# One-hot comparisons read PSUM, and layer 0's reciprocal, products and scan share one PSUM bank

## What was changed

- A copy of the row 0 to 127 is put in PSUM as f32 (`iota_p`), and the one-hot comparisons of the histogram and of the sort read it there, as `tensor_tensor` in place of `scalar_tensor_tensor` with the bf16 copy in SBUF.
- In `edges01` the tiles r, t and m in SBUF, each doubly buffered, give way to one PSUM bank without a second buffer (`mish_p`): the exponential of ScalarE writes it, two products work in it in place, and the scan reads it. The exponential waits for the scan of the unit before. To free the bank, the two `flat` buffers of layer 1 share one, and the transposes into it wait for both scans of the unit before.
- ScalarE's `front1` (the copy of layer 1's attributes and the mask of fresh segments) moves to just behind `index`; on VectorE `layer1` moves to the head of the step.

```diff
+        iota_p = sort.enter_context(nc.psum_tensor("iota_p", [P, 512], F32))[:, 0:P]
...
+                    dve.tensor_copy(iota_p, iota)
...
-                                dve.scalar_tensor_tensor(hot_lane[:, un.s * 2 + j, 0:TPC - 1], bcast_mid(iota_b[:, :], TPC - 1), 0.0,
+                                dve.tensor_tensor(hot_lane[:, un.s * 2 + j, 0:TPC - 1], bcast_mid(iota_p, TPC - 1),
                                                   bcast_last(lane[0][:, bass.ds(at, TPC - 1)], P),
-                                                  ALU.add, ALU.is_equal).then_inc(lanes, 1)
+                                                  ALU.is_equal).then_inc(lanes, 1)
...
-                            dve.scalar_tensor_tensor(hot_lane[:, ch.s], bcast_mid(iota_b[:, :], TPC), 0.0,
-                                              bcast_last(lane[0][:, cols], P), ALU.add, ALU.is_equal).then_inc(hot_made, 1)
+                            dve.tensor_tensor(hot_lane[:, ch.s], bcast_mid(iota_p, TPC),
+                                              bcast_last(lane[0][:, cols], P), ALU.is_equal).then_inc(hot_made, 1)
...
-                            dve.scalar_tensor_tensor(dlane[:, ch.s], bcast_mid(iota_b[:, :], TPC), 0.0,
-                                              bcast_last(lane[1][:, cols], P), ALU.add, ALU.is_equal).then_inc(dhot_made, 1)
+                            dve.tensor_tensor(dlane[:, ch.s], bcast_mid(iota_p, TPC),
+                                              bcast_last(lane[1][:, cols], P), ALU.is_equal).then_inc(dhot_made, 1)
...
-                cap, u, w, log, r, t, m, scan = (sb("e0_" + n, [P, 2, CH], F32, ctx) for n in
-                                                 ("cap", "u", "w", "log", "r", "t", "m", "scan"))
+                cap, u, w, log, scan = (sb("e0_" + n, [P, 2, CH], F32, ctx) for n in ("cap", "u", "w", "log", "scan"))
+                mish_p = bank("e0_mish", ctx, P, CH)
...
-                flat = [bank(f"e1_flat{s}", ctx, P, W) for s in range(2)]
+                flats = bank("e1_flats", ctx, P, 2, W)
+                flat = [flats[:, s, :] for s in range(2)]
...
-                            wait(pe, summed, un.n - 1)
-                            wait(pe, topped, un.n - 1)
+                            wait(pe, summed, un.n)
+                            wait(pe, topped, un.n)
...
-                            wait(act, t_made, un.n - 1)
-                            act.activation(r[:, un.p], log[:, un.p], ACT.Exp, scale=-1.0).then_inc(r_made, 1)
+                            wait(act, scanned, un.n)
+                            act.activation(mish_p, log[:, un.p], ACT.Exp, scale=-1.0).then_inc(r_made, 1)
...
-                        pipeline(act, [(index, 0), (move_early, 3), (bias, 4), (invert, 5), (expo, 4), (front1, 3), (store1, 6), (store0, 8)], UNITS, RING)
+                        pipeline(act, [(index, 0), (front1, 3), (move_early, 3), (bias, 4), (invert, 5), (expo, 4), (store1, 6), (store0, 8)], UNITS, RING)
...
-                            dve.scalar_tensor_tensor(t[:, un.p], w[:, un.p], 1.0, r[:, un.p], ALU.mult, ALU.mult).then_inc(t_made, 1)
+                            dve.tensor_tensor(mish_p, w[:, un.p], mish_p, ALU.mult).then_inc(t_made, 1)
...
-                            wait(dve, scanned, un.n - 1)
-                            dve.scalar_tensor_tensor(m[:, un.p], t[:, un.p], 1.0, y[:, un.s], ALU.mult, ALU.mult).then_inc(m_made, 1)
+                            dve.tensor_tensor(mish_p, mish_p, y[:, un.s], ALU.mult).then_inc(m_made, 1)
...
-                            dve.tensor_tensor_scan(scan[:, un.p], keep0[:, un.s], m[:, un.p],
+                            dve.tensor_tensor_scan(scan[:, un.p], keep0[:, un.s], mish_p,
...
-                        pipeline(dve, [(square, 2), (bound, 1), (mish, 3), (layer1, 1)], UNITS, RING)
+                        pipeline(dve, [(layer1, 1), (square, 2), (bound, 1), (mish, 3)], UNITS, RING)
```

More of the change, by code:

```diff
@@ L364, in hots @@
                                 at = (un.n * 2 + j) * TPC
-                                dve.scalar_tensor_tensor(hot_lane[:, un.s * 2 + j, 0:TPC - 1], bcast_mid(iota_b[:, :], TPC - 1), 0.0,
+                                dve.tensor_tensor(hot_lane[:, un.s * 2 + j, 0:TPC - 1], bcast_mid(iota_p, TPC - 1),
                                                   bcast_last(lane[0][:, bass.ds(at, TPC - 1)], P),
-                                                  ALU.add, ALU.is_equal).then_inc(lanes, 1)
-                                dve.scalar_tensor_tensor(hot_blk[:, un.s * 2 + j], bcast_mid(iota_b[:, 0:BLOCKS], TPC), 0.0,
+                                                  ALU.is_equal).then_inc(lanes, 1)
+                                dve.tensor_tensor(hot_blk[:, un.s * 2 + j], bcast_mid(iota_p[:, 0:BLOCKS], TPC),
                                                   bcast_last(blk[0][:, bass.ds(at, TPC)], BLOCKS),
-                                                  ALU.add, ALU.is_equal).then_inc(blks, 1)
+                                                  ALU.is_equal).then_inc(blks, 1)
                         pipeline(dve, [(index, 0), (hots, 1)], UNITS, RING)
@@ L549, in hots @@
                             wait(dve, place_cast, ch.n + 1 - RING)
-                            dve.scalar_tensor_tensor(hot_lane[:, ch.s], bcast_mid(iota_b[:, :], TPC), 0.0,
-                                              bcast_last(lane[0][:, cols], P), ALU.add, ALU.is_equal).then_inc(hot_made, 1)
-                            dve.scalar_tensor_tensor(hot_blk[:, ch.s], bcast_mid(iota_b[:, 0:BLOCKS], TPC), 0.0,
-                                              bcast_last(blk[0][:, cols], BLOCKS), ALU.add, ALU.is_equal).then_inc(hot_made, 1)
+                            dve.tensor_tensor(hot_lane[:, ch.s], bcast_mid(iota_p, TPC),
+                                              bcast_last(lane[0][:, cols], P), ALU.is_equal).then_inc(hot_made, 1)
+                            dve.tensor_tensor(hot_blk[:, ch.s], bcast_mid(iota_p[:, 0:BLOCKS], TPC),
+                                              bcast_last(blk[0][:, cols], BLOCKS), ALU.is_equal).then_inc(hot_made, 1)
                             wait(dve, row_in[ch.s], ch.landed(1))
@@ L563, in dst_hots @@
                             wait(dve, dadded, ch.n + 1 - RING)
-                            dve.scalar_tensor_tensor(dlane[:, ch.s], bcast_mid(iota_b[:, :], TPC), 0.0,
-                                              bcast_last(lane[1][:, cols], P), ALU.add, ALU.is_equal).then_inc(dhot_made, 1)
-                            dve.scalar_tensor_tensor(dblk[:, ch.s], bcast_mid(iota_b[:, 0:BLOCKS], TPC), 0.0,
-                                              bcast_last(blk[1][:, cols], BLOCKS), ALU.add, ALU.is_equal).then_inc(dhot_made, 1)
+                            dve.tensor_tensor(dlane[:, ch.s], bcast_mid(iota_p, TPC),
+                                              bcast_last(lane[1][:, cols], P), ALU.is_equal).then_inc(dhot_made, 1)
+                            dve.tensor_tensor(dblk[:, ch.s], bcast_mid(iota_p[:, 0:BLOCKS], TPC),
+                                              bcast_last(blk[1][:, cols], BLOCKS), ALU.is_equal).then_inc(dhot_made, 1)
                         def follow(ch):
```

## What the kernel has to compute

```python
# layer 0
sent = jnp.take(nodes, senders, axis=0)
edge_feat = mish(sent + edges @ We_kernel + We_bias)      # mish(x) = x * tanh(softplus(x))
aggr = jax.ops.segment_sum(edge_feat, receivers, num_segments=num_nodes)
...
# layer 1
seg_sum = jax.ops.segment_sum(edge_attr, row, num_segments=N)
seg_max = jax.ops.segment_max(edge_attr, row, num_segments=N)
```

## The kernel as it stood

| | before |
|---|---|
| median of 3 runs | 4800.73 us (4799.09 to 4808.56) |
| the profiled execution | 4794.16 us |
| its span | 4792.4 us |
| busy, PE / DVE / ACT / POOL | 62% / 68% / 34% / 71% of the span |
| busy in the sort, 240 to 1210 us of 970 us | PE 524.7, DVE 655.9, ACT 142.8, POOL 745.5 us |
| busy in `edges01`, 1290 to 2240 us of 950 us | PE 528.5, DVE 496.2, ACT 448.3, POOL 721.3 us |

### Its profile

The page is one execution under the profiler, slowest core; times in us unless marked ns, Lnnn a source line. Parts: engine busy times, 40 slices in busy tenths (PEclk is TensorE's granted clock), DMA queues, the critical chain, the costliest instruction groups (busy, mean ns, idle before and its releaser), DMA issues. The chain is left out here.

```text
span 4792.4 us, 79506 instructions
## 1 busy us (share of the span) xinstructions
PE 2976.6 (62%) x16421; PEld 2271.6 (47%) x16421; DVE 3245.0 (68%) x8135; ACT 1621.4 (34%) x4109; POOL 3399.7 (71%) x3443
## 2 busy tenths in 40 slices
PE   3355555555355555555748888888846666666666
PEld 2255555455333333333548888877734333333333
DVE  8666666666455555555847777777656888888885
ACT  7411111111144444444413333333222444444442
POOL 6677777777677777776557777777643777777773
PEclk9999999999965555555569999999955899888996
DMA  2133333333266766665158787788532666666662
GB/s 56 41 77 75 76 76 76 75 76 76 68 196 208 211 206 210 207 209 182 38 203 291 275 284 278 274 280 278 203 79 65 182 180 183 184 183 184 183 180 69
DMA packets 666451, 775.94 MB, mean 162 GB/s; under 512 B 259392, under 2 KB 529587, under 8 KB 666388
## 3 DMA queue, kind: packets, MB, share of 16 engines
q1 hardware_dynamic: 404340, 454.83, 31.0%
q0 software_dynamic: 111360, 133.32, 12.1%
q10 hardware_dynamic: 150688, 187.09, 10.9%
HBM read 428.34 MB, written 346.54 MB: 162 GB/s over the span
## 5 line engine op out<-in xcount | busy, mean ns | idle before, releaser
L652 POOL DMA_INDIRECT rec_s<-r_rec,r_place_i x808 | 819.7, 1015 | 247.5 <-issue 227.7
L2052 POOL DMA_INDIRECT e_bg<-b_tab,e_idx x808 | 768.2, 951 | 257.8 <-issue 218.8
L1840 POOL DMA_INDIRECT e_feats<-n_tab,e_idx x808 | 762.3, 943 | 246.3 <-issue 237.4
L1583 POOL DMA_INDIRECT e_x<-in_x,e_idx x707 | 727.1, 1028 | 237.6 <-issue 213.0
L614 PE MATMUL r_got<-r_seen,r_hot_t 128*128 128x25 f32 x1616 | 379.7, 388 | 445.8 <-issue 302.5
L614 PEld LDWEIGHTS r_got<-r_seen,r_hot_t 128*128 128x128 f32 x1616 | 359.9, 328 | 461.9 <-issue 306.7
L556 DVE SCALAR_TENSOR_TENSOR r_junk<-r_row,key,consts 128x128 bf16<-128x128 int32 x808 | 237.6, 349 | 339.1 <-DMA r_row<-in_src_flat 339.1
L1903 PE MATMUL e_qp<-e_qg,e_same 128*128 128x194 f32 x1616 | 306.3, 344 | 134.1 <-DVE e_prod L1980 92.7
L2092 PE MATMUL e_z<-e_h,e_w 128*128 128x512 f32 x404 | 258.0, 725 | 196.2 <-ACT e_h L2112 196.2
L1637 PE MATMUL e_z<-e_attr,e_we 32*128 32x512 f32 x202 | 205.9, 1121 | 273.6 <-DMA e_x<-in_x,e_idx 175.8
L1913 PE MATMUL e_sump<-e_weighted,e_same 128*128 128x194 f32 x1616 | 367.9, 386 | 2.6 <-ACT e_rows L1952 0.2
(11 more groups left out here) (371 smaller groups left out, 7084.1 us busy)
## 6 DMA issues: line engine op xcount, KB each, us to landing
run<-e_rows ACTq DMA_DIRECT2D x404, 256.0 KB
run<-e_rows ACTq DMA_DIRECT2D x101, 784.0 KB
q_rows<-e_zero SPq DMA_DIRECT2D x101, 776.0 KB
e_qg<-q_rows SPq DMA_DIRECT2D x101, 776.0 KB
r_row<-in_src_flat SPq DMA_DIRECT2D x202, 256.0 KB
a_rows<-e_zero SPq DMA_DIRECT2D x101, 512.0 KB
e_ag<-a_rows SPq DMA_DIRECT2D x202, 256.0 KB, 3.8
e_dst<-dst_keys SPq DMA_DIRECT2D x101, 256.0 KB
```

What stands on the lines that cost most here:

```text
L652: pool.indirect_dma_start(rec_s, bass.IndirectOffsetOnAxis(place_i[:, ch.s, t:t + 1], 0), rec[:, ch.s, t, :], None).then_inc(sent[ch.s], 16)
L1583: pool.indirect_dma_start(sent_x[:, un.s, q, h, :], None, a["x"], bass.IndirectOffsetOnAxis(idx[:, un.s, h, q:q + 1], 0)).then_inc(got[un. ...
L1840: pool.indirect_dma_start(feats[:, un.s, t, 0:D], None, n_tab, bass.IndirectOffsetOnAxis(idx[:, un.at(four), t:t + 1], 0)).then_inc(got[un ...
L2052: pool.indirect_dma_start(b_g[:, ch.s, t, :], None, b_tab, bass.IndirectOffsetOnAxis(idx[:, ch.s, t:t + 1], 0)).then_inc(got[ch.s], 16)
```

## On the chip

New time over old: 0.9843, so faster.

| | before | after |
|---|---|---|
| median | 4804.65 us (4799.09 to 4816.95, 4 runs) | 4731.49 us (4726.40 to 4735.03, 4 runs) |
| the profiled execution, its span | 4794.16, 4792.4 us | 4726.40, 4724.6 us |
| first transfer of the sort issued at | 215.7 us | 206.6 us |
| sort, first to last of 808 issues | 1066.0 us | 1033.5 us |
| edge stage, first of 707 gathers to the next stage's first issue | 966.7 us | 938.6 us |

The ratio is 0.9843, with a 95% interval of 0.9821 to 0.9866: 73 us less. The spans differ by 67.8 us. Three stages gained 70 us: the histogram with what lies around it 9 us, the sort 32 us (1065.97 to 1033.52 us), the edge stage 28 us; what follows them took 2 us more.

A forecast was written before the change was run, and what follows sets the result against it. GpSimd's issues of indirect transfers were taken to bound the sort and the edges; waits of 44 + 52 = 96 us at most, four fifths won, about 78 us, gave 4722 us, between 4685 and 4780.

The forecast's parts named there:

- The main cause: Sort and edges: GpSimd waits for its index while VectorE reads two SBUF operands; 96 us of waits at most.
- GpSimd sets the time of the sort and of the edge stage: Both stages: GpSimd issues transfers one after another, idle only 0.30 us between two; VectorE has time to spare.
- Four fifths of the 96 us of waits come back, 78 us: Waits of 44 us in the sort and 52 us in the edges; four fifths won, about 78 us.
- What stays with two SBUF inputs is short: Four equality products a chunk and layer 0's square keep two SBUF inputs, all short; no separate size given.
- With one bank ScalarE waits for the scan of the unit before, and that fits into its wait for layer 0's matmul sum (z), barely: Edges: the exponential waits about 2.4 us a unit; ScalarE's 2.75 us wait for z can take it, barely.
- The slower kernel that was feared: Edges: a unit of 10.1 us, not 9.4, costs 71 us and eats the sort's 35: 4837 us; slower 0.09.
- the edge stage gives back what its issues lose: Edges: 73 ns x 707 = 52 us of issue waits, four fifths of them taken as time won.
- The new order: Edges: one bank makes ScalarE stand still about 2.4 us a unit, taken up by its wait for z.

## Looking back

### Why the prediction was right

**The main cause.** The kernel got 73 us faster because most of GpSimd's issues of indirect transfers that had waited for VectorE no longer do. GpSimd takes 0.94 to 0.96 us for such an issue. One that began inside a VectorE instruction with two SBUF inputs was held: it ended 0.75 us after layer 0's scan, and 0.82 us after its products and its square. With one of the two operands in PSUM it keeps its 0.94 to 0.96 us. The mean issue fell from 1015 to 964 ns over 808 in the sort, from 1028 to 963 over 707 in the edge stage and from 1099 to 944 over 101 in the histogram, 103 us of GpSimd's time. VectorE's own work got no shorter. Putting back into SBUF only the row that the comparisons read, with the new form of the instruction kept, took the kernel from 4731 to 4778 us; putting back only layer 0's shared tile took it to 4770 us. Beside a scan of layer 1 that had one input in PSUM all along, no issue was held even before the change (42 issues, 0.944 us in the mean).

This is what the Trainium skill says in "SBUF — State Buffer", section "Who interferes with whom": a VectorE instruction with two SBUF inputs contends with a GpSimd instruction that reads SBUF, as the second input comes through the shared read interface, and whoever issues first has it to the end. The traces agree. Issues that began inside the scan, with at least 0.3 us of it to go, took 1.42 us in the mean before the change and 0.94 us after it. Six of the 31 before had begun within 0.1 us of the scan's start: they took their 0.94 to 0.95 us, and the scan took 0.04 us more. By the same section an instruction with one input can contend as well in the modes that use both port pairs, `tensor_scalar` among them; this fits the `min` (440 ns for 512 elements, against about 690 of the products), beside which 15 issues took 1.15 us in the mean.

**GpSimd sets the time of the sort and of the edge stage.** Right for its issues: it stays idle about 0.30 us between two, and the stretch from the first to the last of them fell by 32 us in the sort, where issues lost 41, and by 45 in the edge stage, where they lost 46. It doesn't set the end of the edge stage, as below.

**Four fifths of the 96 us of waits come back, 78 us.** The total came out near (73 us in the medians, 68 in the profiles), but its terms didn't, and that it did is in part luck. More of the waits went than forecast: 41 us in the sort, of 44, and 46 in the edge stage, of 52. But the two stages gave only 32 + 28 = 60 us of time, as the edge stage gave 28 us and not 42; the histogram, left out of the sum, gave 9 us more.

**What stays with two SBUF inputs is short.** Right: after the change 316 issues in 400 us of the edge stage took 6 us more than 0.944 us each, where 300 had taken 26 us more. About half of what is left lies at the `min`, which has one input.

**With one bank ScalarE waits for the scan of the unit before, and that fits into its wait for layer 0's matmul sum (z), barely.** Right, and the size too: 2.4 us a unit were forecast, 211 us over 83 units were measured, 2.5 each, and its wait for z fell from 220 us to nothing. With a second bank, so that this wait was gone, the edge stage took 937.5 us against 938.6. The slower kernel that was feared, with 10.1 us a unit, stayed away: the gathers took 8.9.

**The step that failed: the edge stage gives back what its issues lose.** Of 46 us, 18 came back as a longer drain, 42 us after the last gather in place of 24. At 8.9 us a unit of gathers, what follows them fell behind from about the middle of the stage, at 9.1 to 9.2 us a unit. The cause is the store of 776 KB of zeros a unit that rides in this stage. On the sync queue a load that had taken 0.54 us to issue took 2 to 3 us, and the engine that issues there, which had waited 366 us in 750 for free buffers, waited 22. With the zeros written in the sort instead, that issue took 0.54 us again, the chain kept up at the same pace of the gathers, the drain was 28 us and the stage 924.6 us. The kernel as a whole won nothing by it, at 4799 us, as the sort then took 1118 us in place of 1034. Whether the queue or all transfers of the stage together are the limit stays open.

**The new order.** It had been counted as free. With the shared tile in SBUF the edge stage took 984 us, against 967 before: order and single buffer cost 17 us by themselves, 12 of them as held issues and 5 in the drain, and the PSUM bank brings 46. Which part of the order costs it (the attribute copy at the head of ScalarE's step, layer 1 at the head of VectorE's, one bank for `flat`) wasn't tried.

### What to carry to other kernels

Where GpSimd's issues pace a stage, compare the shortest and the mean issue in the trace, and look at what VectorE read when a long one began; here operands moved to PSUM won 73 us with VectorE as busy as before. When the pacing engine gets faster, look ahead to what runs beside it: here stores of zeros that had held nothing up at 9.3 us a unit held the stage back at 8.9. Work that is parked in a stage because there is room takes that room from the next improvement.

### What the runs showed of the hardware

- A held issue ended 0.75 us after layer 0's scan, 0.82 us after its products, its square and its `min`, and 0.83 us after a comparison of the sort, of the 0.94 to 0.96 us that it takes alone. One that began in the last 0.2 us of the scan therefore lost next to nothing (0.94 to 0.96 us).
- It goes both ways: all ten scans of the kernel before that took 1.32 to 1.33 us, in place of 1.28 to 1.29, had an issue that began 0.07 us after their start, and it was not held.
- A comparison of 512 elements a partition took 684 ns with one f32 operand in PSUM and about 690 ns with both in SBUF (f32 and bf16, or bf16 twice), so the move to PSUM cost VectorE nothing.
- A load of the sync queue that takes 0.54 us to issue took 2 to 3 us, in seven units of eight, from about unit 20 of 101 on (1440 us). The lag of the chain grew only from about unit 50, and ScalarE's waits for a load of this queue, after the one for the first, began at 1788 us: long issues showed the trouble about 350 us before a wait named it.
